# A Mamba-2 mixer's recurrent state, stored as dense 64-column blocks instead of with blocks of zeros

**Profile.** How to read it: one execution, slowest core, us unless ns; L and a number is a source line. 1 busy time by engine, 2 the same in 40 slices (tenths; PEclk the granted TensorE clock), 3 DMA queues, 4 the chain that set the end, 5 groups by cost and what they waited for, 6 DMA issues and landing times. The chain is left out here.

```text
span 742.3 us, 14590 instructions; the slowest of 8 cores (724.8 to 742.3 us)
## 1 busy us (share of the span) xinstructions
PE 635.2 (86%) x5432; PEld 508.0 (68%) x5432; DVE 524.9 (71%) x1106; ACT 380.2 (51%) x659; POOL 333.0 (45%) x301
## 2 busy tenths in 40 slices
PE   5888899998999999989885499987997978698994
PEld 4766677666676766667664478876897766577883
DVE  3878888589875988563773588764998667645556
ACT  4685676777766777763541244431774501251220
POOL 4755756656564666554783220000554316212231
PEclk9999999999999999985996689998997999999998
DMA  8210100000000000040000500003241000000000
GB/s 238 95 28 6 33 14 13 14 13 6 13 14 13 14 13 7 12 140 13 14 20 1 187 1 0 1 1 112 96 141 59 2 2 1 2 1 1 1 0 29
DMA packets 32182, 25.44 MB, mean 34 GB/s; under 512 B 16248, under 2 KB 27828, under 8 KB 32112
## 3 DMA queue, kind: packets, MB, share of 16 engines
q1 hardware_dynamic: 30496, 22.90, 10.5%
q10 hardware_dynamic: 1616, 1.61, 0.7%
HBM read 23.18 MB, written 1.31 MB: 33 GB/s over the span
## 5 line engine op out<-in xcount | busy, mean ns | idle before, releaser
L797 POOL TENSOR_TENSOR mix_decay<-mix_decay,mix_cb 128x512 f32<-128x512 f32 x128 | 160.9, 1282 | 35.5 <-ACT mix_cb L656 22.5
L885 DVE SCALAR_TENSOR_TENSOR mix_xbc<-mix_ps_proj,keep_small,mix_xbc 128x512 f32<-128x512 f32 x144 | 107.8, 750 | 12.5 <-ACT mix_xbc L677 8.5
L608 ACT ACTIVATE mix_decay<-mix_ps_decay 128x1024 f32<-128x1024 f32 x64 | 65.8, 1028 | 51.4 <-PE mix_ps_decay L503 51.3
L975 DVE TENSOR_TENSOR mix_state<-mix_state,mix_sums 64x256 f32<-64x256 f32 x64 | 51.1, 798 | 24.0 <-PE mix_ps_off L522 23.0
L74 PE MATMUL mix_ps_proj<-keep_x_hi,keep_w_hi 128*128 128x512 f32 x120 | 57.1, 476 | 9.3 <-DVE mix_xbc L885 5.8
L368 PE MATMUL mix_ps_misc<-mix_decay,mix_x_blocks 128*32 128x128 f32 x1024 | 43.4, 289 | 15.5 <-POOL mix_decay L797 10.0
L677 ACT ACTIVATE mix_xbc<-mix_ps_proj,keep_small 128x512 f32<-128x512 f32 x48 | 37.3, 778 | 32.3 <-PE mix_ps_proj L76 32.3
L990 DVE TENSOR_TENSOR mix_y<-mix_y,mix_ps_diag 64x128 f32<-64x128 f32 x128 | 36.4, 284 | 21.7 <-PE mix_ps_diag L467 18.5
L75 PE MATMUL mix_ps_proj<-keep_x_lo,keep_w_hi 128*128 128x512 f32 x120 | 49.9, 416 | 0.0
L76 PE MATMUL mix_ps_proj<-keep_x_hi,keep_w_lo 128*128 128x512 f32 x120 | 49.9, 416 | 0.0
L2162 POOL TENSOR_TENSOR moe_h_lo<-moe_h,moe_h_hi 128x512 fp32r<-128x512 f32 (+1 forms) x20 | 22.3, 1123 | 59.2 <-ACT moe_h_hi L2138 59.2
(11 more groups left out here) (445 smaller groups left out, 1901.4 us busy)
## 6 DMA issues: line engine op xcount, KB each, us to landing
sum_gu_raw<-w_gate_up SPq DMA_DIRECT2D x8, 512.0 KB, 3.9
keep_mov<-parts_scratch SPq DMA_DIRECT2D x192, 4.0 KB
all_u<-x_groups SPq DMA_DIRECT2D x4, 512.0 KB, 11.4
mix_xbc<-w_proj SPq DMA_DIRECT2D x4, 512.0 KB, 12.3
mix_x_res<-x SPq DMA_DIRECT2D x16, 128.0 KB, 2.0
sum_d_raw<-w_down SPq DMA_DIRECT2D x8, 256.0 KB, 4.3
keep_stat<-parts_scratch SPq DMA_DIRECT2D x96, 8.0 KB
mix_xbc<-w1T SPq DMA_DIRECT2D x1, 768.0 KB, 5.1
```

The costliest lines, as they stand in the source:

```text
L608: nc.scalar.activation(decay[:, unit % 2], ps_decay[:], ACT.Exp).then_inc(exp_done, 1)
L797: mm = nc.gpsimd.tensor_tensor(d4[:, t], d4[:, t], cb[:, sc % 2, g:g + 1, :].broadcast_to([P, 8, Q]), ALU.mult)
L885: mm = nc.vector.scalar_tensor_tensor(to, ps_proj[:, tile % 2], conv_w[:, j, 3 - d:4 - d], to, ALU.mult, ALU.add)
L975: nc.vector.tensor_tensor(st, st, el.broadcast_to([64, 4, 8, HP]), ALU.mult).then_inc(state_ready, 1)
```

**Timings so far.**

| what | value |
|---|---|
| median of 3 runs | 741.69 us (741.59 to 742.78) |
| profiled execution | 744.07 us, its slowest core's span 742.3 us |
| spans of the cores | 724.8 to 742.3 us |
| granted TensorE clock, mean of a core | 0.909 to 0.960 |
| PE busy | 635.2 us (86%) |
| DVE busy | 524.9 us (71%) |
| ACT busy | 380.2 us (51%) |
| POOL busy | 333.0 us (45%) |
| state's multiply on DVE, L975 | 64 instructions, 51.1 us |
| product from the state on PE, L522 | 256 passes, 37.5 us |

**Reference program.**

```python
rep = h // g
Bm = jnp.repeat(Bm, rep, axis=2)
Cm = jnp.repeat(Cm, rep, axis=2)
...
Y_diag = jnp.einsum('bcshn,bczhn,bhcsz,bczhp->bcshp', Cm, Bm, Lm, X)
decay_states = jnp.exp(A_cum[..., -1:] - A_cum)
states = jnp.einsum('bcshn,bhcs,bcshp->bchpn', Bm, decay_states, X)
...
new_states = jnp.einsum('bhzc,bchpn->bzhpn', decay_chunk, states)
states = new_states[:, :-1]
state_decay_out = jnp.exp(A_cum)
Y_off = jnp.einsum('bcshn,bchpn,bhcs->bcshp', Cm, states, state_decay_out)
return (Y_diag + Y_off).reshape(b, l, h, p)
```

**Patch.** The state becomes [128, 4, 64]: the even group's block on partitions 0 to 63, the odd one's on 64 to 127, and no zeros. `from_state` becomes two calls per half chunk, each over one half of the partitions into its own 64 columns of `ps_off`; the second one comes behind `to_state` and a wait on a new semaphore. `masked_sums` lays the decays of even and odd groups on the same partitions as the state, so `update_state` is one multiply and one addition over 128 partitions. The counts of `state_ready` halve. The new semaphore `off_half` is declared beside the others.

```diff
@@ -136,14 +136,14 @@
         gate = b.sb("gate", [P, 2, 4, GROUP])
         decay = b.sb("decay", [P, 2, 2, 512])
         cb = b.sb("cb", [P, 2, G, Q])
-        sums = b.sb("sums", [P, 2, 4, H])
+        sums = b.sb("sums", [P, 2, 3, H])
         x_blocks = b.sb("x_blocks", [P, 2, H, 2, HP])
...
         b_tok = b.sb("b_tok", [P, 512])
-        state = b.sb("state", [P, 4, 2, Q])
+        state = b.sb("state", [P, 4, Q])
         yg = b.sb("yg", [P, 4, P])
         yg_hi = b.sb("yg_hi", [P, 4, P], F32R)
         yg_lo = b.sb("yg_lo", [P, 4, P], F32R)
@@ -340,7 +340,7 @@
                     if c < 0:
                         pe.wait_ge(rows_in, 32)
                         pe.wait_ge(gate_read, 3)
-                    wait(pe, state_ready, 8 * (c + 1))
+                    wait(pe, state_ready, 4 * (c + 1))
                     for k in range(4):
                         mm = nc.tensor.transpose(ps_turn[:, k * P:(k + 1) * P], xbc[:, k, t0:t0 + P], ident[:])
                     mm.then_inc(xt_done, 1)
@@ -383,17 +383,21 @@
                     if s == 2:
                         wait(pe, off_read, c + 1)
                         wait(pe, gated, c)
-                        wait(pe, state_ready, 8 * (c + 1))
+                        wait(pe, state_ready, 4 * (c + 1))
                         pe.wait_ge(reset_ready, 1)
                         if c < 0:
                             pe.wait_ge(gate_read, 4)
-                        from_state(t0, 0)
+                        from_state(t0, 0, 0)
                         pe.wait_ge(btok_ready, c + 2)
                         to_state(0)
+                        pe.wait_ge(off_half, 2 * (c + 1) + 1)
+                        from_state(t0, 0, 1)
                     if s == 3:
-                        pe.wait_ge(state_ready, 8 * (c + 1) + 4)
-                        from_state(t0, 1)
+                        pe.wait_ge(state_ready, 4 * (c + 1) + 2)
+                        from_state(t0, 1, 0)
                         to_state(1)
+                        pe.wait_ge(off_half, 2 * (c + 1) + 2)
+                        from_state(t0, 1, 1)
                 if s > 0 and -1 <= n < UNITS - 2:
                     decays(n + 2)
                 if inside(i, 4, q + 1, CHUNKS) and s in (1, 2):
@@ -514,14 +518,15 @@
                                               xbc[rows, 4 + k, toks], xbc[rows, 8 + k, toks], start=True, stop=True)
                 mm.then_inc(cb_done, 1)
 
-            def from_state(t0, blk):
-
+            def from_state(t0, blk, a):
+
+                rows = slice(64 * a, 64 * a + 64)
                 toks = slice(t0 + Q * blk, t0 + Q * blk + Q)
                 out = ps_off[Q * blk:Q * blk + Q].rearrange("t h p -> t (h p)")
                 for k in range(4):
-                    mm = nc.tensor.matmul(out[:, k * P:(k + 1) * P], xbc[:, 8 + k, toks],
-                                          state[:, k].rearrange("n a c -> n (a c)"), start=True, stop=True)
-                mm.then_inc(off_done, 1)
+                    cols = slice(k * P + a * Q, k * P + a * Q + Q)
+                    mm = nc.tensor.matmul(out[:, cols], xbc[rows, 8 + k, toks], state[rows, k], start=True, stop=True)
+                mm.then_inc(off_done if a else off_half, 1)
 
             def to_state(blk):
 
@@ -546,8 +551,14 @@
 
             def masked_sums(c):
 
-                for k in range(4):
-                    mm = nc.tensor.matmul(ps_misc[:, k * H:(k + 1) * H], sum_masks[:, k, :], dt[:, c, :], start=True, stop=True)
+                for k in range(2):
+                    nc.tensor.matmul(ps_misc[:, k * H:(k + 1) * H], sum_masks[:, k, :], dt[:, c, :], start=True, stop=True)
+                steps = dt[:, c].rearrange("t (k a h) -> t a k h", k=4, a=2)
+                for blk in range(2):
+                    for a in range(2):
+                        rows = slice(64 * a, 64 * a + 64)
+                        to = ps_misc[rows, 2 * H + blk * H // 2:2 * H + (blk + 1) * H // 2].rearrange("n (k h) -> n k h", k=4)
+                        mm = nc.tensor.matmul(to, sum_masks[:, 2 + blk, rows], steps[:, a], start=True, stop=True)
                 mm.then_inc(sums_done, 1)
 
             def sum_steps(g):
@@ -610,7 +621,7 @@
             def exp_sums(c):
                 act.wait_ge(sums_done, c + 1)
                 wait(act, off_read, c - 1)
-                nc.scalar.activation(sums[:, c % 2].rearrange("p a h -> p (a h)"), ps_misc[:, 0:4 * H],
+                nc.scalar.activation(sums[:, c % 2].rearrange("p a h -> p (a h)"), ps_misc[:, 0:3 * H],
                                      ACT.Exp).then_inc(sums_ready, 1)
 
             x_high(0)
@@ -966,19 +977,14 @@
 
             def update_state(sl, blk, c):
 
-                base = 8 * c + 4 * blk
                 v.wait_ge(off_done, 2 * c + blk + 1)
-                for a in range(2):
-                    rows = slice(64 * a, 64 * a + 64)
-                    st = state[rows, :, a, :].rearrange("n k (h p) -> n k h p", p=HP)
-                    el = sums[rows, sl, 2 + blk, :].rearrange("n (k a h) -> n k a h", k=4, a=2)[:, :, a, :, None]
-                    nc.vector.tensor_tensor(st, st, el.broadcast_to([64, 4, 8, HP]), ALU.mult).then_inc(state_ready, 1)
+                st = state[:].rearrange("n k (h p) -> n k h p", p=HP)
+                el = sums[:, sl, 2, blk * H // 2:(blk + 1) * H // 2].rearrange("n (k h) -> n k h", k=4)[:, :, :, None]
+                nc.vector.tensor_tensor(st, st, el.broadcast_to([P, 4, 8, HP]), ALU.mult).then_inc(state_ready, 1)
                 v.wait_ge(st_done, 2 * c + blk + 1)
-                for a in range(2):
-                    rows = slice(64 * a, 64 * a + 64)
-                    v.wait_ge(state_ready, base + a + 1)
-                    new = ps_turn[rows, 0:4 * Q].rearrange("n (k c) -> n k c", k=4)
-                    nc.vector.tensor_tensor(state[rows, :, a, :], state[rows, :, a, :], new, ALU.add).then_inc(state_ready, 1)
+                v.wait_ge(state_ready, 4 * c + 2 * blk + 1)
+                new = ps_turn[:, 0:4 * Q].rearrange("n (k c) -> n k c", k=4)
+                nc.vector.tensor_tensor(state[:], state[:], new, ALU.add).then_inc(state_ready, 1)
 
             def assemble(slot, half):
```

More of the change, by code:

```diff
@@ L161, in mixer_phase @@
          du_ready, bt_done, btok_ready, cb_done, cb_ready, off_done, st_done, state_ready, reset_ready, off_read,
-         y_ready, yt_done, gated, yg_hi_ready, yg_lo_ready, out_done, bn_done, stat_done, stage_done, stage_read, out_read, inverse_ready, d_ready, mags_ready, mags_done, limits_ready) = (b.sem(n) for n in (
+         y_ready, yt_done, gated, yg_hi_ready, yg_lo_ready, out_done, bn_done, stat_done, stage_done, stage_read, out_read, off_half, inverse_ready, d_ready, mags_ready, mags_done, limits_ready) = (b.sem(n) for n in (
             "init x_hi_ready x_lo_ready proj_done begun conv_read gate_read wrapped taps final bias_set "
@@ L165, in mixer_phase @@
             "du_ready bt_done btok_ready cb_done cb_ready off_done st_done state_ready reset_ready off_read "
-            "y_ready yt_done gated yg_hi_ready yg_lo_ready out_done bn_done stat_done stage_done stage_read out_read inverse_ready d_ready mags_ready mags_done limits_ready").split())
+            "y_ready yt_done gated yg_hi_ready yg_lo_ready out_done bn_done stat_done stage_done stage_read out_read off_half inverse_ready d_ready mags_ready mags_done limits_ready").split())
         (w_step_in, masks_in, small_in, wo_in, rows_in, log_done, signs_ready, step_exp_done, one_plus_ready, back_ready, rest_of_e, ln_done,
```

**After the run.** Run time went down by 1.3%.

| what | before | after |
|---|---|---|
| median of 6 runs | 742.24 us (738.53 to 744.62) | 733.17 us (729.60 to 735.61) |
| ratio to the kernel before | 1 | 0.9874, 95% interval 0.9834 to 0.9914 |
| profiled execution / its slowest core's span | 744.07 / 742.3 us | 731.65 / 729.9 us |
| passes on TensorE | 5432 | 5752 |
| PE busy, slowest core | 635.2 us | 629.4 us |

The kernel is faster by 9.07 us by the medians, 9.4 us by the ratio (742.24 x 0.0126); the interval of the ratio leaves 3 us either way. The page after, part 5: line, engine, operation, operands, count, busy us, mean ns, idle time before.

The account below looks back on a forecast made before the run. The prediction took TensorE to bound the light chunks and VectorE to hold it back in the heavy ones. VectorE's relief 5, product 3, masked sums minus 2 gave 6 us saved: 736 us, range 729 to 742.

Parts of the forecast that it names:

- TensorE bounds the light chunks and VectorE holds it back in those with many convolution taps: Mixer, 30 us stretches: VectorE 26.44 and TensorE 26.50 us busy in heavy chunks, 20.63 and 28.05 in light ones.
- VectorE's relief, 5 us: Nine heavy mixer chunks, about 23 us each: reaching the light ones' TensorE share would give 10.7 us; half was counted.
- A 128-partition instruction costs what a 64-partition one does, at least 27 us less on VectorE: State's VectorE instructions, eight to four per chunk: at least 0.84 us less per half chunk, 27 us over 32.
- The narrower product saves 0.1 us per half chunk, 3 us: TensorE's product from the state: 16 passes of 64 columns take 0.54 to about 1.09 us, against 1.09 for 8 of 128.
- The masked sums cost 2 us: Masked sums on TensorE: 8 passes become 12, 8 of them narrower, some 0.15 us more, 2 us over 16 chunks.
- The product's end comes 0.45 us later for VectorE, which then needs 0.84 less: Each half chunk: the product's second half ends behind the update's matmuls, 0.45 us later; VectorE then needs 0.84 us less.
- The way to a slower kernel, 64 added drains of 0.17 us: TensorE's added group changes cost 11 us, VectorE's relief returns only 7: 746 us; slower by over 0.2% had chance 0.11.

**Why the prediction was right in its direction and range, and wrong in how it got there.**

The forecast was 736 us (729 to 742), faster; the kernel took 733.17 us against 742.24, ratio 0.9874. The gain has two causes of similar size. The first is time on TensorE around the product of C and the state: with the state dense, one half chunk's product and update took 1.37 us against 1.63 in the traces, and with the product alone put back to its old width (each pass then works on 128 columns, the 64 of the state read twice, which is the old work with another result), the ratio went to 0.9945, so this part is worth about 5.3 us of the 9.4. The second is VectorE's halved instruction count, about 4.4 us: with four instructions per half chunk put back alone, the ratio was 0.9933. Each of these two figures has about 3.5 us either way, so the totals don't rank them. The intervals of the mixer at the full clock do, 6.3 us against 3.7, and by them the product is the main cause.

- **TensorE bounds the light chunks and VectorE holds it back in those with many convolution taps.** The first half held, the second did not. Before the change five consecutive chunks (the 8th interval to the 12th), heavy and light, took 21.3 to 21.5 us at the full clock, where the prediction had about 23 for a heavy one. A steady chunk followed TensorE's stretches alone: 21.51 us before, 20.92 after.
- **VectorE's relief, 5 us, because heavy chunks would come nearer to the light ones' TensorE share.** This is the step that failed. Its size was near (about 4.4 us), and that is luck, because the route was wrong. The steady chunks did not move with VectorE's load: 20.93 us with four instructions and 20.92 with two. The gain sits in a few places where TensorE waits for the finished state. The 2nd interval of the mixer took 22.83 us with four instructions and 20.28 with two, the 6th 22.38 and 20.92. Part comes back in the intervals behind them (21.12 against 21.83, 20.30 against 20.92). With those, and the first, 13th and 15th intervals (0.23, 0.32 and 0.46), the sum is 3.7 us at the full clock.
- **A 128-partition instruction costs what a 64-partition one does, at least 27 us less on VectorE.** Held: the addition took 0.42 us at either width, and VectorE's busy time fell by 37.0 us. Some 9 us of the part above 27 are multiplies that GpSimd holds up once in place of twice: the multiply fell by 22.6 us (51.1 to 28.5), of which 13.5 is the halved count at 0.42 us.
- **The narrower product saves 0.1 us per half chunk, 3 us.** Mis-sized: 0.26 us per half chunk. It is not the passes that became cheaper: from the first one's start to the last one's the product took 0.82 us before and 0.92 in its two halves after. With both halves placed together, ahead of the update, the first half chunk's stretch took 1.63 us, as before, and the second's 1.81. What went is the meeting of two shapes, with 0.17 us in which no weights were loaded ahead of the update, and passes of product and update now overlap where they meet. The prediction priced added changes of shape and missed that this one disappears.
- **The masked sums cost 2 us.** Failed: 0.84 us per chunk against 0.83. Instead ScalarE's exponential over 192 columns in place of 256 took 0.33 us against 0.38. The instruction behind it, which releases TensorE's next group, started 0.23 us after the exponential instead of 0.28. That fits the 0.05 us that remains between the kernel before (21.50) and the one with the wide product put back (21.45), but no run changed the exponential alone.
- **The product's end comes 0.45 us later for VectorE, which then needs 0.84 less.** Held in kind: the multiply began 1.47 us after the product's start (204.41 - 202.94) against 1.12 before (207.44 - 206.32), 0.35 later; the addition ended after 3.19 us (206.13 - 202.94) against 4.01 (210.33 - 206.32).
- **The way to a slower kernel, 64 added drains of 0.17 us.** It did not occur. Product and update now share one shape, and the two changes of shape that the masked sums gained left their time as it was (0.84 against 0.83). The nearest thing to it is the same kernel with the two halves of the product side by side, where the added wait is exposed and the overlap given up: 743.99 us, the whole gain lost.

The sum of 6 us was thus made of a term of 5 by a route that does not exist, a term of 3 that is 5 to 6, and a cost of 2 that is none.

At the full clock the intervals add up to 10.6 us: the product 6.3 (0.53 in each of nine steady intervals, 0.37 in the 3rd, 0.55 in the 13th, 0.57 in the 15th), VectorE 3.7, the exponential some 0.6 (0.05 in about twelve). The measured 9.4 us, with 3 either way, agrees. One thing is left open: the clock may give a part back. The granted clock, as the mean of all cores over the whole execution, averaged 0.940 in 23 executions of the kernel before and 0.933 in 5 of the changed one. It was 0.932 with four VectorE instructions put back (10 executions), 0.938 with the wide product put back (12) and 0.936 with the two halves of the product together (9). So it was lowest in the two kernels whose TensorE stretches are the shortest. What that costs in time no run isolated.

**What to carry to other kernels.**

Price a matmul change by the start of the next group, not by busy sums: here the busy time of the product rose by 10.1 us while the stretch became 0.26 us shorter. Look for idle time between groups of different shape, and look whether neighbouring groups can have one shape. When two halves of a product must wait for one another, put independent matmuls of the same shape between them, for here, without them, the gain was nothing. Work taken off an engine that isn't the bottleneck pays only where the bottleneck waits for its result, so count those waits in place of spreading the saving over the stage.

**What the runs showed of the hardware.**

- A gap of 0.17 us stood ahead of the weight loads where the shape of the matmuls went from 128*64 to 64*64; a 64*64 group behind another 64*64 group had none, and its first pass started before the last of the group ahead (203.34 and 203.40).
- Weight loads that wait for the last result of their own engine stood idle 0.20 us where nothing stands between.
- 32 passes of 64 columns and 64*64 shape took 1.37 us, 43 ns each; 8 passes of 128 columns with 16 of 64 took 1.46 us without the gap. Alone, the 8 passes of a half of the product started every 66 ns (0.46 us over 7 steps), the 8 wide ones every 117 ns (0.82 over 7), so two narrow ones are no cheaper than a wide one.
- A VectorE multiply with its operands in SBUF, 0.42 us undisturbed, took 2.34 us while a GpSimd instruction of 2.41 us ran; an addition with an operand in PSUM kept to 0.42.
- The granted clock averaged 0.940 over 23 executions of the kernel before and 0.933 over 5 of the changed one.
